# Attention scores in two fp16 parts with head pairs in the row halves, fp16 projections, and PSUM banks named by hand

**Profile.** One profiled execution on the slowest core, in us unless ns is written; L12 is line 12 of the kernel. 1 busy time (PEld: TensorE's weight loads), 2 busy tenths in 40 slices (PEclk: granted clock), 3 DMA queues, 4 the chain that ended last, 5 costly groups with the idle time before them and its releaser, 6 DMA issues.

```text
span 617.0 us, 13024 instructions
## 1 busy us (share of the span) xinstructions
PE 587.3 (95%) x4080; PEld 349.6 (57%) x4080; DVE 494.2 (80%) x1258; ACT 319.1 (52%) x593; POOL 299.8 (49%) x504
## 2 busy tenths in 40 slices
PE   8889788999999999999999999999999999999995
PEld 7544354654656555664556546574556646446674
DVE  5488968996799859988599877989599877993766
...
GB/s 182 273 177 225 215 27 178 2 73 151 124 168 38 3 239 110 162 1 109 164 153 87 1 212 113 176 10 67 172 148 125 1 177 96 201 6 3 36 1 35
DMA packets 47724, 68.49 MB, mean 111 GB/s; under 512 B 4857, under 2 KB 43641, under 8 KB 44793
## 3 DMA queue, kind: packets, MB, share of 16 engines
...
...
HBM read 38.44 MB, written 29.36 MB: 110 GB/s over the span
## 4 chain that ended last, share of the span: by engine, by line
PE 76%; DVE 6%; ACT 5%; POOL 5%; DMA 4%; issue 4%; SPq 1%; POOLq 0%; DVEq 0%
PE ring L699 16%; PE max_bank L614 10%; PE acc L648 9%; PE ring L636 9%; PE acc L716 7%; PE ring L591 7%; PE ring L672 4%; ACT probs L776 4%; PE ring L598 4%; DMA k_stack<-k_slots 2%; PE max_bank L619 2%; PE ring L656 2%; POOL probs L1046 2%; PE ring L685 1%; POOL tern_down L1089 1%
## 5 line engine op out<-in xcount | busy, mean ns | idle before, releaser
L776 ACT ACTIVATE probs<-ring 128x512 f32<-128x512 f32 x320 | 170.6, 605 | 45.8 <-PE ring L636 44.2
L1046 POOL TENSOR_SCALAR_AFFINE_SELECT probs<-probs 128x256 f32<-128x256 f32 (+1 forms) x320 | 121.1, 404 | 127.9 <-ACT probs L776 127.2
L900 DVE CUSTOM_DVE_ANT_0 max_bank<-max_bank,causal_wide 128x384 f32<-128x384 f32 (+1 forms) x256 | 157.1, 637 | 14.1 <-PE max_bank L614 10.9
L614 PE MATMUL max_bank<-k_stack,q_stack 112*128 112x384 bf16 (+3 forms) x512 | 122.2, 301 | 6.2 <-DVE neg_max L900 2.1
L1082 POOL TENSOR_TENSOR hidden_lo<-hidden,hidden_hi 128x512 f16<-128x512 f32 (+1 forms) x72 | 75.2, 1050 | 63.4 <-ACT hidden_hi L807 63.1
L636 PE MATMUL ring<-q_stack,k_stack 114*128 114x512 bf16 (+3 forms) x512 | 103.6, 300 | 1.4 <-DVE attn L925 0.5
L795 ACT ACTIVATE gating<-ring,tanh_scale 128x512 f32<-128x512 f32 (+1 forms) x72 | 45.9, 639 | 74.1 <-PE ring L699 74.1
L648 PE MATMUL acc<-probs,v_ones 128*32 128x512 f32 (+3 forms) x1024 | 79.9, 437 | 2.8 <-POOL probs L1046 2.8
L614 PEld LDWEIGHTS max_bank<-k_stack,q_stack 112*128 112x128 bf16 x512 | 46.2, 98 | 52.2 <-DVE neg_max L900 13.5
L904 DVE TENSOR_REDUCE neg_max<-max_bank 128x2 f32<-128x512 f32 (+1 forms) x96 | 63.8, 686 | 11.5 <-PE max_bank L619 9.7
L636 PEld LDWEIGHTS ring<-q_stack,k_stack 114*128 114x128 bf16 x512 | 44.6, 97 | 49.3 <-issue 17.4
...
## 6 DMA issues: line engine op xcount, KB each, us to landing
...
```

The source lines that it names most:

```text
L614: mm = pe.matmul(max_bank[k][:, width * i:width * (i + 1)], q_stack[0:MAX_ROW, 4 * g + h, P * tile:P * (tile + 1)], k_stack[0:MAX_ROW, 4 * ...
L776: rg.drained(act.activation(probs[:, g % 2, n, :], rg.bank(step)[:, :], ACT.Exp), step)
L900: dve.tensor_tensor_reduce(scores, scores, causal_wide[:, SEQ - width:SEQ], -1.0, LOWEST_START, ALU.add, ALU.min, neg_max[:, g, first_col: ...
L1046: return pool.affine_select(out=v, in_=v, compare_op=ALU.is_ge, fill=0.0, base=0, pattern=([[0, blocks]] if blocks > 1 else []) + [[1, P]] ...
```

**Old kernel.**

- time, median of 2: 621.9 us (620.71 to 623.1)
- span of the profiled execution: 617.0 us
- PE busy: 587.3 us (95%)
- DVE busy: 494.2 us (80%)
- ACT busy: 319.1 us (52%)
- POOL busy: 299.8 us (49%)
- moved by DMA: 68.49 MB

**Task.**

```python
qkv = x @ Wqkv + bqkv                                  # (8,512,256) @ (256,768)
scores = jnp.einsum('bhid,bhjd->bhij', q, k) / 4.0     # 16 heads of 16
scores = scores + slope_h * -(i - j) + causal(-inf)    # slope_h = 2 ** (-h / 2)
out = jnp.einsum('bhij,bhjd->bhid', softmax(scores), v)
x = layernorm(x + out @ Wo + bo)
scale = mean(abs(W)) + 1e-8                            # for each of W_up, W_gate, W_down (1024 wide)
W_q = clip(round(W / scale), -1, 1) * scale
x = layernorm(x + (silu(x @ up_q.T) * (x @ gate_q.T)) @ down_q.T)
```

**Patch.** q and k are scaled by a power of two that is found at run time from norms of x, of the weights and of the biases, and split into two fp16 parts; three products of parts take the place of six, so that a head's data, slope, mask and maximum rows fit into 64. Two heads stand in the two row halves of each stack, and their matmuls address rows 0 to 63 and rows 64 to 127. The projections to q, k and v are three fp16 products of high and low parts (weights and x split on the chip) instead of one fp32 product. The mask matmuls of the maxima are gone: DVE adds the mask and takes the minimum of the negated scores for every tile, one instruction for each. The second split of q and k goes to one subtraction, by GpSimd in the loop, and ACT reads all projections and all PV sums out of PSUM. GpSimd takes a power for the scale and computes the scales. Every step that fills PSUM names its bank, of all eight, and all six order lists are new; the filler matmuls are gone.

```diff
-HI, MID, LO = range(3)
-Q_SLOTS = (HI, HI, HI, MID, LO, MID)
-K_SLOTS = (LO, MID, HI, HI, HI, MID)
+HI, LO = range(2)
+Q_SLOTS = (HI, HI, LO)
+K_SLOTS = (LO, HI, HI)
 PRODUCTS = len(Q_SLOTS)
-assert len(set(zip(Q_SLOTS, K_SLOTS))) == PRODUCTS and all(q + k <= 2 for q, k in zip(Q_SLOTS, K_SLOTS))
+assert len(set(zip(Q_SLOTS, K_SLOTS))) == PRODUCTS and (LO, LO) not in zip(Q_SLOTS, K_SLOTS)
 DATA_ROWS = DH * PRODUCTS
-MAX_ROW = 112
+MAX_ROW = DATA_ROWS + 14
 STACK_ROWS = MAX_ROW + 2
-CONST_ROWS = P - DATA_ROWS
-GROUP = 40
-
-RING = 4
+CONST_ROWS = STACK_ROWS - DATA_ROWS
+GROUP = 47
+SLOPE_ROWS = DATA_ROWS + 3
+PAIRS = HEADS // 2
+
+BANKS = 8
 WARM_UP = 9
...
-FILLERS = (20, 4, 1, 1, 1, 1, 1, 1, 1, 1, 1, 1)
-MASK_BY_DVE = 2
-EXP_UNITS = 10
-MAX_UNITS = 11
+UNITS = 10
+SLOPE_SCALE = 64.0
+MAX_SCALE = 2.0 ** 15
+SMALLEST = 2.0 ** -100
+GROUP_MASK = -61440.0
...
+def head_of(g, place):
+
+    side, i = divmod(place, 2)
+    return HEADS // 2 * (g // 2) + 4 * side + 2 * (g % 2) + i
 
 
 def max_unit(n):
 
-    if n == 0:
-        return [0, 1, 2, 3], 0
-    if n < 3:
-        return [2 * (n - 1), 2 * (n - 1) + 1], 1
-    return ([n - 3], 2) if n < 7 else ([n - 7], 3)
+    k, side = divmod(n, 2)
+    if k == 0:
+        return side, [(0, 1, 0), (1, 1, 256)]
+    if k < 3:
+        return side, [(k - 1, 0, 0), (k - 1, 2, 128)]
+    return side, [(k - 3, 3, 0)]
...
 def exp_unit(n):
 
-    pair, k = divmod(n, 5)
-    if k == 4:
-        return [(2 * pair, 2, 0), (2 * pair + 1, 2, 256)]
...
-def piece(head, key_tile):
-
-    for n in range(EXP_UNITS):
-        for h, j, col in exp_unit(n):
-            if (h, j) == (head, key_tile):
+    k, side = divmod(n, 2)
+    if k == 2:
+        return side, [(0, 2, 0), (1, 2, 256)]
+    i = 0 if k < 2 else 1
+    return side, [(i, 0, 0)] if k in (0, 3) else [(i, 3, 0), (i, 1, 128)]
...
-    split.0 exp.3.2 qk.1 exp.3.3 part_write.0.1 exp.3.4 nt.1 exp.3.5 qk_out.1 exp.3.6 exp.3.7 exp.3.8 nt_out.1
-    exp.3.9 pv.2.0 split.1 pv.2.1 pv.2.2 pv.2.3 pv.3.0 nt.2 part_write.1.0 part_write.0.2 pv.3.1 pv.3.2
-    part_write.1.1 nt_out.2 pv.3.3 at.0 nt.3 nt_out.3 part_write.1.2 wo.0.0 at.1 wo.1.0 wo.0.1 wo.1.1 stack_read.0
+    max.0.7@2 v.0@5 v.1@4 v_out.0 take.0.7 ln1 v_out.1 max.0.5@5 take.0.5 max.1.9@6 take.1.9 qk.3@7 v.2@5 load_res max.0.6@4
+    take.0.6 max.1.6@7 v_out.2 max.0.9@5 take.0.9 x1t.0@0 x1_lo.0 x1t.1@1 x1_lo.1 take.1.6 part_write.3.1 qk.2@2 max.1.2@4
+    max.0.3@0 max.0.0@3 max.0.4@6 max.0.1@5 take.0.1 up.0@1 up.1@2 gate.0@7 load_next take.1.2 take.0.3 take.0.0 gate.1@3
+    take.0.4 swish.0 up.2@0 part_write.3.0 swish.1 max.1.4@2 up.3@5 swiglu.0 hidden_hi.0 max.0.2@4 swiglu.1 hidden_hi.1
+    gate.2@1 take.1.4 max.1.3@7 swish.2 part_write.2.0 max.1.0@2 gate.3@0 swish.3 swiglu.2 hidden_hi.2 take.1.0 swiglu.3
+    v.3@3 v_out.3 part_write.2.1 take.0.2 up.4@5 max.1.8@6 take.1.8 max.1.5@0 hidden_hi.3 max.0.8@3 xsq take.0.8 up.5@4
...
+        norms = sb("norms", [P, 3], F32)
+        bounds = sb("bounds", [P, 2], F32)
+        to_raise = sb("to_raise", [P, 3], F32)
+        raised = sb("raised", [P, 3], F32)
+        powers = sb("powers", [P, 3], F32)
+        inverses = sb("inverses", [P, 3], F32)
+        qk_scale = sb("qk_scale", [P, 1], F32)
+        v_scale = sb("v_scale", [P, 1], F32)
+        exp_scale_next = sb("exp_scale_next", [P, 1], F32)
+        exp_scale = sb("exp_scale", [P, 1], F32)
+        qk_bias = sb("qk_bias", [P, QK_TILES], F32)
+        slope_row = sb("slope_row", [3, SEQ], F16)
+        sixteenth_in = sb("sixteenth_in", [3, SEQ], BF16)
+        sixteenth = sb("sixteenth", [3, SEQ], F32)
+        slopes_bf = sb("slopes_bf", [P, 3 * HEADS * SEQ // P], BF16)
+        groups_bf = sb("groups_bf", [MAX_ROW - SLOPE_ROWS, 2, SEQ], BF16)
+        groups = sb("groups", [MAX_ROW - SLOPE_ROWS, 2, SEQ], F16)
+        slopes = sb("slopes", [P, 3 * HEADS * SEQ // P], F16)
...
-        qk_parts = sb("qk_parts", [P, QK_TILES, 3, SEQ], BF16)
-        q_stack = sb("q_stack", [P, HEADS, SEQ], BF16)
-        k_stack = sb("k_stack", [P, HEADS, SEQ], BF16)
...
+        q_stack = sb("q_stack", [P, PAIRS, SEQ], F16)
+        k_stack = sb("k_stack", [P, PAIRS, SEQ], F16)
         neg_max = sb("neg_max", [P, QUADS, P], F32)
-        max_parts = sb("max_parts", [P, QUADS, 2, P], BF16)
-        probs = sb("probs", [P, 2, EXP_UNITS, SEQ], F32)
+        max_parts = sb("max_parts", [P, QUADS, 2, P], F16)
+        probs = sb("probs", [P, 2, UNITS, SEQ], F32)
         v_ones = sb("v_ones", [P, TT, HEADS, 32], F32)
...
-        down_summed = [sem(f"down_summed{i}") for i in range(2)]
+        banks = [ctx.enter_context(nc.psum_tensor(f"bank{i}", [P, 512], F32)) for i in range(BANKS)]
+
+
+        bank_filled = [sem(f"bank_filled{i}") for i in range(BANKS)]
...
+
+        STACK_DMAS = 16 * 6
+        PART_DMAS = 16 * 2
+        MAX_DMAS = 16 * 4
 
         def slots_with(t, part):
...
 
 
-                            sp_at_least(masked, 2 * QUADS, b - 1, QUADS * (half + 1))
-                        if first and half == 0:
-
-                            for g, landed in ((0, first_quad_in), (1, stack_in[0])):
-                                for t, stack in ((0, q_stack), (1, k_stack)):
-                                    sp_at_least(parts_written[t], PART_DMAS, b, PART_DMAS)
-                                    sp.dma_start(stack[0:DATA_ROWS, 4 * g:4 * g + 4, :].rearrange("p h n -> p (h n)"),
-                                                 slots_of(t).rearrange("s (d q h) n -> d q s (h n)", d=DH, q=2)[:, g]).then_inc(landed, 16)
-                            continue
+                            sp_at_least(masked, UNITS * QUADS, b - 1, masks_to(name, (0, 1)) if half == 0 else UNITS * QUADS)
+                        sp_at_least(scales_set, 1, b, 1)
+                        for side in range(2):
+                            sp.dma_start(q_stack[64 * side + DATA_ROWS:64 * side + SLOPE_ROWS, pairs, :],
+                                         slope_row[:, :].unsqueeze(1).broadcast_to([3, PAIRS // 2, SEQ])).then_inc(stack_in[half], 16)
                         for t, stack in ((2 * half, q_stack), (2 * half + 1, k_stack)):
                             sp_at_least(parts_written[t], PART_DMAS, b, PART_DMAS)
-                            sp.dma_start(
-                                stack[0:DATA_ROWS, HEADS // 2 * half:HEADS // 2 * (half + 1), :].rearrange("p h n -> p (h n)"),
-                                slots_of(t).rearrange("s (d h) n -> d s (h n)", d=DH)).then_inc(stack_in[half], 16)
+                            for side in range(2):
...
-                        for part in range(2):
-                            sp.dma_start(
-                                q_stack[MAX_ROW + part:MAX_ROW + part + 1, 4 * g:4 * g + 4, :],
-                                max_parts[0:4 * TT, g, part, :],
-                            ).then_inc(max_in[g], 16)
+                        for side in range(2):
+                            for part in range(2):
+                                row = 64 * side + MAX_ROW + part
+                                sp.dma_start(q_stack[row:row + 1, 2 * g:2 * g + 2, :],
+                                             max_parts[8 * side:8 * side + 8, g, part, :]).then_inc(max_in[g], 16)
...
+                    elif kind == "ssum":
+                        at_least(pe, norms_done, 1, b, 3 if first else 3)
+                        n = 3 if first else 1
+                        rg.filled(pe.matmul(bank[:, 0:n], ones[:, :], norms[:, 0:n], start=True, stop=True), step)
                     elif kind == "qk":
                         t = step[1]
-                        if t == 0:
-                            rg.wait_all_drained(pe, (("tx", 0), ("tx", 1)), step)
+                        if t < 2 and leads(name, step, "qk"):
+                            rg.wait_all_drained(pe, [("tx", f) for f in range(FT)], step)
                             if first:
-                                pe.wait_ge(weights_in[0], 16)
+                                pe.wait_ge(w_lo_done, 1)
                         col = HID * (t % 2) + P * (t // 2)
-                        for f in range(FT):
-                            mm = pe.matmul(bank[:, :], wqkv[:, f, col:col + P], x_t[:, f, :], start=(f == 0), stop=(f == FT - 1))
+                        for w, xs in ((w_hi, x_hi), (w_hi, x_lo), (w_lo, x_hi)):
+                            for f in range(FT):
+                                mm = pe.matmul(bank[:, :], w[:, f, col:col + P], xs[:, f, :], start=(f == 0 and w is w_hi and xs is x_hi),
...
-                            mm = pe.matmul(bank[:, 0:HID], x_t[:, f, P * t:P * (t + 1)], wqkv[:, f, 2 * HID:3 * HID],
-                                           start=(f == 0), stop=(f == FT - 1))
+                        if first and leads(name, step, "v"):
+                            pe.wait_ge(w_lo_done, 2)
+                        for xs, w in ((x_hi, w_hi), (x_lo, w_hi), (x_hi, w_lo)):
```

(202 more changed lines are left out.)

528 lines of the change are left out of this document (258 added, 270 removed).

**Outcome.** The kernel now needs 25.2% more time.

The kernel after takes 777.2 us (two runs, 775.82 to 778.61) against 621.9 us: 1.252 times the time before (interval 1.239 to 1.266). It is 155 us slower, where 48 us less were forecast.

A forecast was written before the change was run, and what follows sets the result against it. TensorE was taken to bound the steady pipeline, with VectorE deciding how much of its saving shows. The sum was 621.9 - 49 (seven passes) + 6 (start) - 4 (stack reads), about 575 us; predicted 574 us, range 545 to 602.

The forecast's parts named there:

- 61 to 63 us of work: Steady pass: VectorE's work stays near 61 to 63 us, with 16 us of added minima per sequence against 8 and 6 saved.
- 3 us of idle time: Steady pass: idle time counted with VectorE's 61 to 63 us to reach about 65 us.
- 65 us a pass: Steady passes: each was to take about 65 us, so that seven passes save 49 us.
- 64 were forecast: TensorE's work: to fall by about 64 us in all, near 8 us a pass.
- 12 and 17: TensorE: removed mask matmuls save 12 us; a quarter less streaming in the q, k and v projections saves 17 us.
- VectorE was to decide how much of the gain shows: Steady pass: with TensorE's work cut by near 8 us, VectorE's load decides how much of it shows.
- The forecast's way to a slower end: Passes: halves hardly overlap, VectorE's minima hold hand-given banks, passes grow 2 us: about 638 us; slower by over 2%: 0.05.
- The row halves were to save 35 us: Score matmuls: two heads overlap in row halves; perfect pairs save 58 us, partly alternating order counted as 35 us.
- a gain of 4 us for smaller stacks: Transfers: smaller stack reads were to return about 4 us.
- The start was to grow by 6 us: Start: a serial chain of norms, power, scales and casts adds about 6 us.

**Why the prediction was wrong.**

**Main cause.** The kernel after is 155 us slower because TensorE stands still 157 us more: its idle time between matmuls went from 55 to 212 us. The largest share that a run isolates is the hand-given PSUM banks. With nothing but the bank numbers changed, all steps and their order kept, the kernel took 727.1 us instead of 777.2: 50 us. The next is the way of the maxima to the second set of scores: with the new names and two transfers for each group of heads instead of four, it took 695.0 us, 32 us less again. Together these two are 82 us of the 155; the rest has no run that isolates it. Beside the idle time, the lowered clock costs 48 us more and changes of the matmul's shape 30 us more; the smaller work and the overlap of the row halves give 80 us back.

**The length of a pass was taken from busy time.** This is the step that failed: less work on TensorE was to shorten each pass until VectorE, with 61 to 63 us of work, bounds it, and 3 us of idle time on top gave 65 us a pass. That TensorE bounded the pass before was read rightly: 71.31 us busy in a window of 72 us, at full clock. (The window is a little longer than a pass, which took 70.7 us; seven passes of 65 us would have saved 40 us and not 49.) And TensorE's work did fall, by 70.5 us where 64 were forecast: 13.7 us of masks and 20.5 us of projections against 12 and 17, and 36.4 us of overlap against 35. Fillers of 9.4 us that fed nothing went too. But busy time gives the length of a pass only if work of one engine can move freely past the waits of another. Here every engine has a fixed order and each step a fixed bank. The passes grew from 70.7 to 84 to 89 us while TensorE was busy 57.66 us in 72 and VectorE 46.02. Neither's busy time set the pass. The 3 us of idle time in the forecast came from no row; the waits that were put at nothing are, as far as runs isolate them, those for named banks (50 us) and for the maxima's transfers (32 us).

**How a bank's name costs 6 us.** The third v projection was given the bank that held scores whose minimum VectorE takes only after the layer norm of another stage. Its wait shows on the v projection's line as "DVE neg_max", five waits with 25.5 us, though the projection needs no maximum. TensorE takes matmuls in order, so all behind it stood too. With the bank numbers changed this wait is gone. The Trainium skill, "TensorE: Matmul & The Clock Gate", section "Step-by-step: what each phase is for", says that only weight loads are pulled ahead and matmuls keep program order. The trace agrees: in the wait shown the next matmuls start only after the 5.89 us. The name opens the way for VectorE's delays, and about half of the wait is such a delay. In the second pass, with the same steps and banks but ahead of the loop, the wait was 2.66 us. In the loop VectorE first stood 3.29 us behind its branch, waiting for nothing that the profile shows, and its layer norm then ran beside GpSimd and took 2.91 us instead of 1.38. These pauses of VectorE, 2.7 to 3.1 us a loop pass, are in every run of the change, also in those with other bank numbers, and in the kernel before with single minima; the kernel before itself has 0.25 us. What they cost there was not tested.

**VectorE was to decide how much of the gain shows.** Its rates were forecast well, 0.28 and 0.43 us for the minima of 128 and 256 columns plus 0.14 us of read-out: they take 315 and 456 ns plus 141 ns, and its busy time was 483.6 us. As a bound it was wrong. With one minimum of 128 columns a bank, VectorE's busy time fell by 133 us and the kernel by 14 us, to 763.0; with the renamed banks by 17 us, from 727.1 to 709.7. The kernel before with the same masked minima, one for each tile, took 661.2 us instead of about 621: TensorE's wait for its two maximum banks went from about 4 to 26.1 us, and a steady pass from 70.7 to 78.7 us with VectorE busy for 63.9 us, near the load that the forecast turned into a pass of 65 us. Of the 26.1 us, 9.6 us come right behind VectorE's pauses at the loop's branch, so the run does not tell how much the length of the minima costs by itself. The forecast's way to a slower end (halves hardly overlap, small minima hold the hand-given banks, passes grow by 2 us) had part of the mechanism: banks held back passes, but the halves did overlap, and the loop's passes grew by 14 to 18 us.

**ScalarE had no term in the sum.** It reads all projections and all PV sums, and a steady pass takes it 48.1 us instead of 38.6. Of the 123 us that TensorE waits for banks in the kernel after, ScalarE's reads end 32. No run took this work back, so its price is open.

**The row halves were to save 35 us.** The overlap came out at 36.4 us by the starts of the matmuls; the 35 us were a guess at how often the order would pair halves, so that they met is in part luck. Two halves do run together in the kernel after (PE alone, timeline; L657 and L673 are the first and the second set of scores, L743 the last matmul of the feed-forward part):

```profile
428.98 0.27 PE L743 MATMUL bank<-tern_down,hidden_lo 128*128 128x256 f16 x1
429.18 0.39 PE L673 MATMUL bank<-q_stack,k_stack 64*128 64x512 f16 x1
429.19 0.39 PE L657 MATMUL bank<-k_stack,q_stack 62*128 62x512 f16 x1
429.41 0.38 PE L673 MATMUL bank<-q_stack,k_stack 64*128 64x512 f16 x3
429.73 0.28 PE L743 MATMUL bank<-tern_down,hidden_hi 128*128 128x256 f16 x1
```

L673 and L657 start 10 ns apart. But the same lines show the price. From L743 (256 columns, 0.107 us at 2.4 GHz) to L673 it is 0.20 us, not 0.11: a change between full rows, a row half and 32 columns costs about 97 ns, and with small steps interleaved there are 413 such changes instead of 96. That term was missing from the sum. With the score matmuls put over full rows the kernel took 769.1 us, 8 us less than with the halves. Net, the halves brought nothing in this kernel.

**The way of the maxima was not in the sum.** The second scores of a group need its maxima transposed, split, and sent to rows of the stack. The two heads of a pair stand in rows 64 apart, so the change sends four transfers of 2.0 KB where two of 4.0 KB went. From the transpose to the landing it takes a median of 5.0 us instead of 3.6, and of that the issue by SyncE alone grew from 1.1 to 2.65 us. With two transfers and the new bank numbers TensorE's wait for them fell from 41.4 to 11.0 us, and the kernel by 32 us. The forecast credited transfers with a gain of 4 us for smaller stacks, from no row, and did not ask which transfer stands between two sets of matmuls.

**The start was to grow by 6 us.** The second pass begins at 118.2 us instead of 83.4, 35 us later. The first 40 us hold 18.57 us of TensorE work instead of 33.18, and the clock there is 0.74 of full. Filler matmuls there lift the clock from 0.70 to 0.89 over 50 us and gain nothing (699.6 against 695.0 us), so the clock of these 50 us does not hold the start. What is left is the chain of norms, power, scales, casts and the first stacks, and the rest of the first pass at half clock; no run isolated either.

**The clock was assumed to stay full.** Before, the mean granted clock was 1.00 in both windows that were read. After, it is 0.95 in the steady part and 0.74 in the first 40 us, and the matmuls under 1.2 GHz instead of 2.4 cost 49.6 us instead of 1.7. As far as the traces show, it follows the idle time: it is low at the start and in passes where TensorE stood still, and with the bank numbers changed alone the idle time fell by 34 us and the lowered clock's part by 10. In the kernel with the reordered lists, the two passes at full clock took 75.7 and 74.3 us, the other four 80.7 to 84.2. In the one with renamed banks and two transfers two passes at full clock took 73.1 and 77.4 us, their neighbours 76.5 to 78.8, so the difference there is small. That part of a wait's cost is paid later, at half clock, fits these numbers; no run separates it.

**What stays open.** With the banks renamed and two transfers the kernel still stands 76 us above the kernel before. Some 32 us of this lie ahead of the second pass and 13.5 us behind the start of the eighth; the rest is spread over the passes between. By the same split it has 153 us of idle time, 28 us of lower clock and 39 us of changes of shape. TensorE's largest waits in its passes are for the layer norm (14.6 us), for the stacks' transfers (13.8 us, of which 7.7 us at the start; 1.5 us in the kernel before) and for GpSimd's causal select (11.7 us). No run took these apart, nor VectorE's pauses at the loop's branch, and whether better lists alone would bring such a kernel under 621.9 us was not tested beyond one reordering, which gave 7 us.
